# A Mamba-style scan with a ternary-weight FFN on eight cores: a new order of TensorE's first products, diagonal matrices for the convolution taps, and sums and roundings moved between ScalarE and VectorE

## The chip, the cores and the metric
One Trainium2 chip, all 8 cores, one launch. Each core computes 128 of the 1024 rows of the output (4 sequences of 256). The time is device microseconds of the slowest core. The cores exchange nothing.

## What is computed
The reference, cut to what matters (DI 256 channels, DS 16 states, DC 4 taps, DR 8, hidden width H 1024):

```
z = layernorm(x); h = ctx
x_in = in_proj_w @ h                                  # 256 channels
u = silu(causal_conv(x_in, conv_w, 4 taps) + conv_b)
dt_lo, Bm, Cm = split(x_proj_w @ u)                   # 8, 16, 16
delta = softplus(dt_proj_w @ dt_lo + dt_proj_b)
state_t = state_{t-1} * exp(delta_t * A) + (delta_t * u_t) * B_t      # 256 x 16 states
y = (sum_n state * C + D * u) * silu(z)
x1 = x + y
t = layernorm(x1)
linear_bit(a, w, g) = act_quant(rmsnorm(a, g)) @ ternary(w)
ternary(w): s = mean(|w|); round(tanh(w / (s + 1e-8))) * arctanh(s)
out = x1 + linear_bit(silu(linear_bit(t, w1, g1)) * linear_bit(t, w2, g2), w3, g3)
```

## The kernel before
Channels lie on the 128 partitions in two halves (e = 0, 1), time (a window of 256 steps, WIN) along the free dimension. The five engines run streams written out by hand, each in program order, tied by semaphores. No planner sets an order.

**Opening.** SyncE issues the loads on one queue: `head` (channel parameters, the context window and in_proj), `xpw`, `xr`, then five 512 KB halves of w1, w2, w3 (lines 233 to 247). ScalarE issues `small` (line 424). TensorE runs 6 warm-up products of a zero tile (`keep_warm`, 128x512 bf16, line 269); they write a bank that is not read. Then come: the taps of channel half 1 spread over all partitions by a product with a matrix of ones on 8 partitions (line 278); the input projection of half 0 (282); dt_proj times the dt rows of x_proj, two products with 8 rows of contraction (285); and the convolution of half 1 as four products of `w4` (tap times in_proj, made by VectorE at line 689) with the shifted context (290). An f32 product runs as two passes, so the profile counts two instructions for one product. Half 0 goes another way: ScalarE scales it with the last tap (436), VectorE adds the three other taps (698). ScalarE copies the dt weights (439) and takes the silu of both halves (441, 443), after which the product of line 299 gives the argument of softplus and VectorE starts with `relu` at line 713. Before that VectorE takes the statistics of `xr` for z (705, 708).

**Softplus and scans.** ScalarE and VectorE make delta for each half (`softplus`, lines 732 to 742). ScalarE copies C out (459), SyncE stores it to DRAM and reads it back on all partitions (250, 254, `crow`). VectorE takes one sum of |w| (line 786) and then 16 scans (751), one per unit of (pair of states, channel half). Beside them ScalarE makes the decays (467) and five sums of |w| (430), TensorE the B products (342) and the sum over states (353), GpSimd the diagonal matrices of B (571), z's normalisation (586 to 595) and the products with C (`times_c`, 606). Scan k of a pair g of 3 or more waits for `times_c` of pair g - 3. The mean of |w| (376) waits for all six sums.

**Behind the scans.** `w_inv` on VectorE (765), then ScalarE's tanh of w1 in two halves, of w2 and of w3 (`w_tanh`, 498). VectorE gates, adds x, takes the layernorm and quantises (799 to 824), TensorE transposes (388), ScalarE moves the result to bf16 (`xq`, 527 and 530). VectorE rounds the weights (`w_round`, 771), TensorE makes gate and up in quarters (399), ScalarE takes silu (535), VectorE multiplies (`hidden`, 834) and applies g3 with GpSimd (843, 656), then the largest magnitude (848), the scale f3 (855) and `hq` (858; the fourth quarter on ScalarE, 546). Half of w3 is rounded by VectorE, half by ScalarE in two steps (521, 523). After TensorE's transposes (412) ScalarE copies three quarters of `hqt` (549) and VectorE one (863); then the last product (418), `ob` (868) and the store.

Of the kernel before, what the change touches and what calls it, by code (L numbers as in the profile page):

```python
# [7 lines left out]
ALU = mybir.AluOpType  # L8
# [32 lines left out]
C_CONVB = C_CONVW + DC  # L41
# [8 lines left out]
R_TAPS = R_DTW + DI  # L50
R_END = R_TAPS + DC * P

# [4 lines left out]
BANK_TAPS = 7  # L57
# [20 lines left out]
def build(nc, out, head, x_rows, x_own, small, xproj_w, w1, w2, w3, g12, g3):  # L78
    with ExitStack() as stack:
# [12 lines left out]
        ones = sb("ones", [DR, P])  # L92
# [17 lines left out]
        w4 = sb("w4", [P, DC, P])  # L110
# [83 lines left out]
        warm_ready ones_ready mean_ready ident_ready nhalf_ready epsw_ready decay_zero small_consts  # L194
        in_done taps_ps w4_done conv1_done wdt_ps wdt_done conv_init conv_tap u0_done u1_done dt_done c_ps c_copied
# [8 lines left out]
        so_done w_lifted hq_done hq_act o_done out_done""".split()  # L204
# [716 lines left out]
```

## Time and profile before

| what | us |
|---|---|
| median of 3 runs | 60.19 |
| lowest, highest of the runs | 59.74, 60.47 |
| the profiled execution's own time | 59.97 |
| its span on the slowest core (core 6), first to last instruction | 57.4 |
| spans of the other cores | 54.0 to 57.4 |
| busy: TensorE, VectorE, ScalarE, GpSimd | 47.4, 40.4, 41.3, 26.9 |

The time is taken around the program and is 2.57 us more than the span of the slowest core. Durations below are those of the profiled execution. In the timeline, instructions of one line that follow each other are merged: start, total, engine, line, and the count after x; what stands in brackets is the idle time of the engine before them and what ended it.

### The profile page before, as it was taken

What the parts mean: (1) busy time and instruction counts of PE and PEld (TensorE: products, weight loads), DVE (VectorE), ACT (ScalarE), POOL (GpSimd) and SP (SyncE); (2) the same over time, 40 slices, a digit from 0 to 9 for tenths busy, and PEclk for the clock granted to TensorE, in tenths of its full rate; (3) what the DMA queues carried; (4) which work ended last, traced back from release to release, by engine and by line L of the source; (5) the groups of instructions that cost most, each with busy time, mean ns of one, the idle gap of its engine ahead of it and who ended that gap; (6) DMA issues with size and microseconds to landing.
All of it is one profiled execution on the core that took longest, in us unless ns stands there. A gap on an engine that the chain in (4) does not pass through costs nothing.

```text
span 57.4 us, 792 instructions; the slowest of 8 cores (54.0 to 57.4 us)
## 1 busy us (share of the span) xinstructions
PE 47.4 (83%) x218; PEld 31.5 (55%) x218; DVE 40.4 (70%) x79; ACT 41.3 (72%) x85; POOL 26.9 (47%) x57
## 2 busy tenths in 40 slices
PE   3999999999983899997999993998994095998900
PEld 1330557777951588874888881894422073445500
DVE  1000469000899999999999999997998927989430
ACT  0800126029497779999999999998999988799600
POOL 5004000000004488649999958498287606883000
PEclk9999999999999999999999999999999999999999
DMA  0694898996000089999970000000000000000002
GB/s 0 142 287 139 215 351 248 304 303 243 21 0 6 0 46 214 266 359 225 323 303 17 6 0 0 0 0 0 0 0 0 0 0 0 6 0 0 0 0 91
DMA packets 3108, 5.90 MB, mean 103 GB/s; under 512 B 392, under 2 KB 1944, under 8 KB 3104
## 3 DMA queue, kind: packets, MB, share of 16 engines
q1 hardware_dynamic: 3088, 5.83, 36.5%
q10 hardware_dynamic: 16, 0.03, 0.4%
q8 instruction: 1, 0.02, 0.1%
q14 instruction: 3, 0.02, 0.1%
HBM read 5.72 MB, written 0.14 MB: 102 GB/s over the span
## 4 chain that ended last, share of the span: by engine, by line
PE 44%; DMA 14%; ACT 13%; DVE 13%; issue 7%; POOL 4%; DVEq 0%; POOLq 0%; ACTq 0%
PE ps L342 13%; DMA crow<-c_rows 11%; ACT wraw L498 9%; PE ps L290 6%; PE ps L269 5%; PE ps L285 3%; PE ps L278 3%; PE ps L299 3%; DVE state L751 3%; DMA c_rows<-cr 2%; PE ps L353 2%; POOL hc L606 2%; DVE amax L848 2%; PE ps L282 2%; PE ps L412 2%
## 5 line engine op out<-in xcount | busy, mean ns | idle before, releaser
L751 DVE TENSOR_TENSOR_SCAN state<-decay,ps 128x512 f32<-128x512 f32 x16 | 17.9, 1195 | 0.0
L342 PE MATMUL ps<-bdiag,dut 128*128 128x256 f32 x64 | 15.5, 385 | 0.9 <-POOL bdiag L571 0.9
L467 ACT ACTIVATE decay<-ndelta,aexp 128x255 f32<-128x255 f32 x32 | 13.6, 503 | 0.0
L342 PEld LDWEIGHTS ps<-bdiag,dut 128*128 128x128 f32 x64 | 11.3, 190 | 3.1 <-POOL bdiag L571 1.5
L571 POOL TENSOR_SCALAR_AFFINE_SELECT bdiag<-bt 128x512 f32<-128x512 f32 x8 | 5.1, 642 | 13.8 <-DVE bt L777 13.1
L606 POOL TENSOR_TENSOR hc<-state,crow 128x512 f32<-128x512 f32 (+1 forms) x8 | 9.6, 1210 | 3.0 <-DVE state L751 1.7
L269 PE MATMUL ps<-warm 128*128 128x512 bf16 x36 | 9.6, 422 | 1.0 <-DVE warm L681 1.0
L269 PEld LDWEIGHTS ps<-warm 128*128 128x128 bf16 x36 | 3.7, 106 | 5.2 <-issue 1.1
L498 ACT ACTIVATE wraw<-wraw,w_inv 128x1024 f32<-128x1024 f32 (+1 forms) x4 | 6.0, 1566 | 0.2 <-DVE w_inv L765 0.2
L430 ACT ACTIVATE wq<-wraw 128x1024 bf16<-128x1024 f32 x5 | 5.3, 1054 | 0.0
L353 PE MATMUL ps<-ident,hc 128*128 128x128 f32 x32 | 4.4, 274 | 0.3 <-DVE hc L759 0.3
L353 PEld LDWEIGHTS ps<-ident,hc 128*128 128x128 f32 x32 | 3.7, 141 | 0.9 <-DVE hc L759 0.5
L689 DVE TENSOR_TENSOR w<-hd,ps 128x512 f32<-128x512 f32 x1 | 0.7, 690 | 4.7 <-PE ps L278 4.7
L713 DVE TENSOR_SCALAR relu<-ps,hd 128x256 f32<-128x256 f32 x2 | 1.0, 484 | 4.2 <-PE ps L299 4.2
L399 PE MATMUL ps<-wq,xq 128*128 128x256 bf16 x16 | 2.1, 272 | 2.1 <-ACT xq L527 1.4
L290 PE MATMUL ps<-hd,w 128*128 128x256 f32 (+3 forms) x8 | 3.8, 652 | 0.0
L436 ACT ACTIVATE xc<-ps,hd 128x256 f32<-128x256 f32 x1 | 0.6, 565 | 4.3 <-PE ps L282 4.3
L771 DVE TENSOR_SCALAR wq<-wraw 128x1024 bf16<-128x1024 f32 x5 | 3.3, 683 | 0.0
L290 PEld LDWEIGHTS ps<-hd,w 128*128 128x128 f32 x8 | 2.5, 330 | 1.2 <-issue 0.7
L399 PEld LDWEIGHTS ps<-wq,xq 128*128 128x128 bf16 x16 | 1.4, 97 | 2.7 <-issue 2.5
L299 PE MATMUL ps<-u,wdt 128*128 128x256 f32 x8 | 2.7, 493 | 0.0
L656 POOL TENSOR_TENSOR hg<-hb,g3b 128x256 f32<-128x256 f32 x2 | 1.4, 728 | 2.5 <-DVE hb L834 2.5
(131 smaller groups left out, 72.4 us busy)
## 6 DMA issues: line engine op xcount, KB each, us to landing
wraw<-w SPq DMA_DIRECT2D x6, 512.0 KB, 8.9
crow<-c_rows SPq DMA_DIRECT2D x2, 512.0 KB, 7.0
g3b<-g SPq DMA_DIRECT2D x1, 512.0 KB, 9.0
hd<-head SPq DMA_DIRECT2D x1, 277.5 KB, 3.2
xr<-x_rows SPq DMA_DIRECT2D x1, 256.0 KB, 4.8
g12b<-g SPq DMA_DIRECT2D x1, 256.0 KB, 8.6
xo<-x_own SPq DMA_DIRECT2D x1, 128.0 KB, 9.2
out<-ob SPq DMA_DIRECT2D x1, 128.0 KB, 1.9
```

Of the source, the lines that this page charges most:

```text
L269: pe.matmul(ps[:, bank, :], warm[:].broadcast_to([P, P]), warm[:].broadcast_to([P, 512]), start=True, stop=True)
L290: last = pe.matmul(ps[:, BANK_IN[1], back:WIN], w4[:, DC - 1 - back, :], ctx[:, 0:WIN - back], start=back == 0, stop=back == DC - 1)
L299: last = pe.matmul(ps[:, BANK_Y[o], 0:WIN], wdt[:, i, o * P:(o + 1) * P], u[:, i, :], start=i == 0, stop=i == NE - 1)
L342: last = pe.matmul(to[:, :, h * P:(h + 1) * P], dut[:, h, e * P:(e + 1) * P], bdiag[:, g, 2 * h:2 * h + 2, :], start=True, stop=True)
L353: last = pe.matmul(ps[:, BANK_Y[e], 0:P], hc[:, g % HBUFS, e, n, :], ident[:], start=False, stop=g == PAIRS - 1 and n == 1, is_transpose=True)
L399: last = pe.matmul(ps[:, (BANK_GATE, BANK_UP)[w][qd], 0:QH], xq[:, 2 * w + kt, :], wq[:, w, at:at + QH], start=kt == 0, stop=kt == 1)
L430: act.activation(wq[:, n, c * WC:(c + 1) * WC], wraw[:, n, c * WC:(c + 1) * WC], ACT.Abs, accum_out=wsum[:, c, n:n + 1]).then_inc(s["wabs_ ...
L467: last = act.activation(decay[:, g % ABUFS, e, n, 1:WIN], ndelta[:, e, 1:WIN], ACT.Exp, scale=aexp[:, a:a + 1])
L498: act.activation(part, part, ACT.Tanh, scale=w_inv[:, n:n + 1]).then_inc(s["wtanh_done"], 1)
L571: pool.affine_select(out=bdiag[:, g], in_=columns.unsqueeze(2).broadcast_to([P, HALVES * 2, P]), compare_op=ALU.is_equal, fill=0.0, base=0 ...
L606: pool.tensor_tensor(hc[:, g % HBUFS, 0:tiles], state[:, g % SBUFS, 0:tiles, :, own], crow[:, 2 * g:2 * g + 2].unsqueeze(1).broadcast_to([ ...
L751: dve.tensor_tensor_scan(state[:, g % SBUFS, e].rearrange("p n l -> p (n l)"), decay[:, g % ABUFS, e].rearrange("p n l -> p (n l)"), ps[:, ...
```

## The change
TensorE gets 8 warm-up products in place of 6, and the order of its first products is new. The product with a matrix of ones, `w4` and the taps in `small` go. The taps of half 1 come in `head`; VectorE multiplies the identity by each tap into `tdiag`, four instructions of 128x128. The input projection is made for half 1 and then half 0; ScalarE copies half 1 to SBUF (`xin1`), and the four products of the convolution take `tdiag` and the shifted `xin1`. The two 8-row products are parted, one before the convolution and one behind it, and so is ScalarE's copy of them. The first half of w1 is loaded second on SyncE's queue. VectorE takes two sums of |w| in place of one: the first behind the taps of half 0, the second in front of the first scan; the aggregation of z's statistics moves to that place too. ScalarE takes four sums, one unit apart from where they stood. Behind the scans, tanh of w3 is taken after the squares of the hidden values; VectorE rounds both halves of w3; ScalarE copies all four quarters of `hqt`; the fourth rounding of w1 and w2 stands ahead of `hidden(0)`.

The diff, cut to its core:

```diff
-        WARM_START, WARM_FFN, WARM_DOWN = 6, 14, 16
-        HQT_ACT, HQT_DVE = (0, 1, 3), (2,)
-        ACT_SUMS = {5: (0, 1), 7: (1, 0), 9: (1, 1), 11: (2, 0), 13: (2, 1)}
-        DVE_SUM = (0, 0)
+        WARM_START, WARM_FFN, WARM_DOWN = 8, 14, 16
+        ACT_SUMS = {6: (1, 0), 8: (1, 1), 10: (2, 0), 12: (2, 1)}
+        DVE_SUMS = ((0, 0), (0, 1))
...
             sp.dma_start(hd[:], head).then_inc(s["ld_head"], 16)
-            sp.dma_start(xpw[:], xproj_w).then_inc(s["ld_proj"], 16)
...
+            load_weights(0, 0)
+            sp.dma_start(xpw[:], xproj_w).then_inc(s["ld_proj"], 16)
             sp.dma_start(xr[:], x_rows.rearrange("(e p) d -> p e d", p=P)).then_inc(s["ld_rows"], 16)
-            load_weights(0, 0)
             load_weights(0, 1)
...
+            pe.wait_ge(s["ld_head"], 16)
+            pe.matmul(ps[:, BANK_IN[1], 0:WIN], hd[:, C_INW + P:C_END], ctx, start=True, stop=True
+                      ).then_inc(s["in1_done"], 1)
+            pe.matmul(ps[:, BANK_IN[0], 0:WIN], hd[:, C_INW:C_INW + P], ctx, start=True, stop=True
+                      ).then_inc(s["in0_done"], 1)
+            def dt_weights(e):
+                pe.matmul(ps[:, BANK_T, e * DI:(e + 1) * DI], sm[:, R_XDT + e * P:R_XDT + (e + 1) * P],
+                          sm[:, R_DTW:R_END], start=True, stop=True).then_inc(s["wdt_ps"], 1)
             pe.wait_ge(s["ld_small"], 16)
-            pe.wait_ge(s["ones_ready"], 1)
-            pe.matmul(ps[:, BANK_TAPS, :], ones[:], sm[:, R_TAPS:R_END], start=True, stop=True
-                      ).then_inc(s["taps_ps"], 1)
-            pe.wait_ge(s["ld_head"], 16)
-            pe.matmul(ps[:, BANK_IN[0], 0:WIN], hd[:, C_INW:C_INW + P], ctx, start=True, stop=True
-                      ).then_inc(s["in_done"], 1)
-            for e in range(NE):
-                last = pe.matmul(ps[:, BANK_T, e * DI:(e + 1) * DI], sm[:, R_XDT + e * P:R_XDT + (e + 1) * P],
-                                 sm[:, R_DTW:R_TAPS], start=True, stop=True)
-            last.then_inc(s["wdt_ps"], 1)
-            pe.wait_ge(s["w4_done"], 1)
+            dt_weights(0)
+            pe.wait_ge(s["xin1_done"], 1)
             for back in range(DC):
-                last = pe.matmul(ps[:, BANK_IN[1], back:WIN], w4[:, DC - 1 - back, :], ctx[:, 0:WIN - back],
+                pe.wait_ge(s["tdiag_done"], back + 1)
+                last = pe.matmul(ps[:, BANK_CONV, back:WIN], tdiag[:, DC - 1 - back, :], xin1[:, 0:WIN - back],
                                  start=back == 0, stop=back == DC - 1)
             last.then_inc(s["conv1_done"], 1)
             pe.wait_ge(s["wdt_done"], 1)
+            dt_weights(1)
             for o in range(NE):
                 for i in range(NE):
                     if o == 0:
+                        pe.wait_ge(s["wdt_done"], i + 1)
...
-            act.wait_ge(s["in_done"], 1)
+            act.wait_ge(s["in1_done"], 1)
+            act.activation(xin1[:], ps[:, BANK_IN[1], 0:WIN], ACT.Copy).then_inc(s["xin1_done"], 1)
+            act.wait_ge(s["in0_done"], 1)
             act.activation(xc[:], ps[:, BANK_IN[0], 0:WIN], ACT.Identity, bias=hd[:, C_CONVB:C_CONVB + 1],
                            scale=hd[:, C_CONVW + DC - 1:C_CONVW + DC]).then_inc(s["conv_init"], 1)
-            act.wait_ge(s["wdt_ps"], 1)
-            act.activation(wdt[:].rearrange("p e o -> p (e o)"), ps[:, BANK_T, :], ACT.Copy).then_inc(s["wdt_done"], 1)
+            def copy_wdt(e):
+                act.wait_ge(s["wdt_ps"], e + 1)
+                act.activation(wdt[:, e, :], ps[:, BANK_T, e * DI:(e + 1) * DI], ACT.Copy).then_inc(s["wdt_done"], 1)
+            copy_wdt(0)
             act.wait_ge(s["conv_tap"], DC - 1)
             act.activation(u[:, 0, :], xc[:], ACT.Silu).then_inc(s["u0_done"], 1)
             act.wait_ge(s["conv1_done"], 1)
-            act.activation(u[:, 1, :], ps[:, BANK_IN[1], 0:WIN], ACT.Silu, bias=hd[:, C_CONVB + 1:C_CONVB + 2]
+            act.activation(u[:, 1, :], ps[:, BANK_CONV, 0:WIN], ACT.Silu, bias=hd[:, C_CONVB + 1:C_CONVB + 2]
                            ).then_inc(s["u1_done"], 1)
+            copy_wdt(1)
...
             w_tanh(0, slice(HH, H))
-            for n in (1, 2):
-                w_tanh(n)
+            w_tanh(1)
...
-            w_round(2, 1, 1)
+            w_tanh(2)
             act.wait_ge(s["f3_done"], 1)
...
-            for qd in HQT_ACT:
+            for qd in range(4):
...
-            dve.memset(ones[:], 1.0).then_inc(s["ones_ready"], 1)
...
-            dve.wait_ge(s["taps_ps"], 1)
-            dve.tensor_tensor(w4[:], hd[:, C_INW + P:C_END].unsqueeze(1).broadcast_to([P, DC, P]),
-                              ps[:, BANK_TAPS, :].rearrange("p (k o) -> p k o", k=DC), ALU.mult
-                              ).then_inc(s["w4_done"], 1)
+            dve.wait_ge(s["ident_ready"], 2)
+            for back in range(DC):
+                w = C_CONVW + 2 * DC - 1 - back
+                dve.tensor_scalar(tdiag[:, DC - 1 - back, :], ident[:], hd[:, w:w + 1], None, ALU.mult
+                                  ).then_inc(s["tdiag_done"], 1)
...
+            def sum_abs(n, c):
+                dve.wait_ge(ld_w[n][c], 16)
+                dve.tensor_reduce(wsum[:, c, n:n + 1], wraw[:, n, c * WC:(c + 1) * WC], AX, ALU.add,
+                                  apply_absolute_value=True).then_inc(s["wabs_dve"], 1)
+            sum_abs(*DVE_SUMS[0])
             dve.wait_ge(s["ld_rows"], 16)
             for e in range(NE):
                 dve.bn_stats(zst[:, e, :], xr[:, e, :]).then_inc(s["zst_done"], 1)
-            for e in range(NE):
-                dve.wait_ge(s["zst_done"], e + 1)
-                dve.bn_aggr(zmv[:, e, :], zst[:, e, :]).then_inc(s["zmv_done"], 1)
...
-                dve.wait_ge(s["wtanh_done"], n + 2)
+                dve.wait_ge(s["wtanh_done"], part + 1 if n == 0 else n + 2)
...
             softplus(1)
-            n, c = DVE_SUM
-            dve.wait_ge(ld_w[n][c], 16)
-            dve.tensor_reduce(wsum[:, c, n:n + 1], wraw[:, n, c * WC:(c + 1) * WC], AX, ALU.add,
-                              apply_absolute_value=True).then_inc(s["wabs_dve"], 1)
+            for e in range(NE):
+                dve.wait_ge(s["zst_done"], e + 1)
+                dve.bn_aggr(zmv[:, e, :], zst[:, e, :]).then_inc(s["zmv_done"], 1)
+            sum_abs(*DVE_SUMS[1])
             for k in range(len(UNITS)):
...
-            hidden(0)
             w_round(1, 1)
-            for qd in range(1, 4):
+            for qd in range(4):
                 hidden(qd)
...
             w_round(2, 0)
-            for qd in HQT_DVE:
-                dve.wait_ge(hqt_ps[qd], 1)
-                dve.tensor_scalar(hqt[:, 2 * qd:2 * qd + 2, :].rearrange("p c t -> p (c t)"), ps[:, BANK_HQ[qd], 0:QH], MAGIC,
-                                  None, ALU.subtract).then_inc(hqt_done[qd], 1)
+            w_round(2, 1)
...
-    params = np.concatenate([tiles(L0_xattn_A_log), tiles(L0_xattn_D), conv_w[:P],
+    params = np.concatenate([tiles(L0_xattn_A_log), tiles(L0_xattn_D), tiles(conv_w),
```

## Rows read from the trace of the kernel before

**Rows 1.** Cores, the first and the last in rank: span and mean granted TensorE clock
```profile
core 0: 54.0 us, clock 0.968
...
core 6: 57.4 us, clock 1.000
```

**Rows 2.** Chain that ended last, core 6: start us, us, what
```profile
18.45 7.29 DMA crow<-c_rows
...
36.16 0.98 PE ps L342 x4
```

**Rows 3.** Timeline of core 6, opening: start, us, engine, line, operation, count, idle before
```profile
0.98 2.74 PE L269 MATMUL ps<-warm 128*128 128x512 bf16 x6 [0.98 <-DVE warm L681]
...
3.68 2.07 PE L278 MATMUL ps<-sm,ones 8*128 8x512 f32 x2
4.51 0.72 POOL L565 TENSOR_SCALAR ddiag<-ident,hd 128x128 f32<-128x128 f32 x2 [2.97 <-DMA hd<-head]
...
5.68 1.22 PE L282 MATMUL ps<-hd 128*128 128x256 f32 x2
...
7.01 0.56 ACT L436 ACTIVATE xc<-ps,hd 128x256 f32<-128x256 f32 x1 [4.30 <-PE ps L282]
7.60 1.51 DVE L698 SCALAR_TENSOR_TENSOR xc<-ps,hd,xc 128x255 f32<-128x255 f32 x3 [1.05 <-ACT xc L436]
...
8.83 3.76 PE L290 MATMUL ps<-hd,w 128*128 128x256 f32 x8
...
9.04 0.74 DVE L705 BATCH_NORM_STATS2 zst<-xr 128x6 f32<-128x256 f32 x2
...
12.63 0.47 ACT L443 ACTIVATE u<-ps,hd 128x256 f32<-128x256 f32 x1 [2.79 <-PE ps L290]
...
14.14 0.48 DVE L713 TENSOR_SCALAR relu<-ps,hd 128x256 f32<-128x256 f32 x1 [4.14 <-PE ps L299]
```

**Rows 4.** Timeline of core 0, opening
```profile
3.65 1.12 PE L278 MATMUL ps<-sm,ones 8*128 8x512 f32 x2
...
4.71 0.70 PE L282 MATMUL ps<-hd 128*128 128x256 f32 x2
...
11.01 0.48 DVE L713 TENSOR_SCALAR relu<-ps,hd 128x256 f32<-128x256 f32 x1 [2.51 <-PE ps L299]
```

**Rows 5.** One stretch of core 0: busy time per engine, then granted clock, DMA share, GB/s
```profile
8.00:9.00 1.00, 1.00 (x4) 0.81 (x3) 0.50 (x3) 0.07 (x1) 0.00 (x0) 0.50 0.94 311
```

**Rows 6.** Timeline of core 6, VectorE: statistics, sum and scans
```profile
9.70 0.30 DVE L708 BATCH_NORM_AGGREGATE zmv<-zst 128x2 f32<-128x6 f32 x2
...
19.73 1.21 DVE L786 TENSOR_REDUCE wsum<-wraw 128x1 f32<-128x1024 f32 x1
20.86 17.88 DVE L751 TENSOR_TENSOR_SCAN state<-decay,ps 128x512 f32<-128x512 f32 x16
```

**Rows 7.** DMA issues of core 6: queue, count, KB each, median us to landing
```profile
wraw<-w SPq DMA_DIRECT2D x6, 512.0 KB, 9.4
```

**Rows 8.** Timeline of core 6, the part behind the scans
```profile
39.45 5.98 ACT L498 ACTIVATE wraw<-wraw,w_inv 128x1024 f32<-128x1024 f32 x4 [0.25 <-DVE w_inv L765]
...
43.66 0.70 PE L388 MATMUL ps<-ident,tq 128*128 128x128 f32 x4 [0.78 <-DVE tq L824]
43.79 1.88 DVE L771 TENSOR_SCALAR wq<-wraw 128x1024 bf16<-128x1024 f32 x3
...
45.33 0.45 ACT L527 ACTIVATE xq<-ps,negm 128x256 bf16<-128x256 f32 x1
...
46.87 0.42 DVE L834 TENSOR_TENSOR hb<-sg,ps 128x256 f32<-128x256 f32 x1 [1.20 <-ACT sg L535]
...
49.98 1.22 DVE L848 TENSOR_REDUCE amax<-hg 128x1 f32<-128x1024 f32 x1
...
52.77 1.20 ACT L549 ACTIVATE hqt<-ps,negm 128x256 bf16<-128x256 f32 x3
...
54.53 0.48 DVE L868 SCALAR_TENSOR_TENSOR ob<-ps,so,x 128x256 f32<-128x256 f32 x1 [0.87 <-PE ps L418]
```

More of the change, by code:

```diff
@@ L40 @@
 C_CONVW = C_D + NE
-C_CONVB = C_CONVW + DC
+C_CONVB = C_CONVW + NE * DC
 C_DTB = C_CONVB + NE
@@ L49 @@
 R_DTW = R_XDT + DI
-R_TAPS = R_DTW + DI
-R_END = R_TAPS + DC * P
+R_END = R_DTW + DI
 BANK_IN = (0, 1)
 BANK_T = 2
-BANK_TAPS = 7
+BANK_CONV = 7
 BANK_Y = (3, 4)
@@ L91, in build @@
         sm = sb("sm", [DR, R_END])
-        ones = sb("ones", [DR, P])
         xpw = sb("xpw", [P, NE, BC])
@@ L108, in build @@
         ddiag = sb("ddiag", [P, NE, P])
-        w4 = sb("w4", [P, DC, P])
+        tdiag = sb("tdiag", [P, DC, P])
+        xin1 = sb("xin1", [P, WIN])
         wdt = sb("wdt", [P, NE, DI])
@@ L193, in build @@
         names = """ld_head ld_small ld_proj ld_rows ld_own ld_g c_stored stored
-        warm_ready ones_ready mean_ready ident_ready nhalf_ready epsw_ready decay_zero small_consts
-        in_done taps_ps w4_done conv1_done wdt_ps wdt_done conv_init conv_tap u0_done u1_done dt_done c_ps c_copied
+        warm_ready mean_ready ident_ready nhalf_ready epsw_ready decay_zero small_consts
+        in0_done in1_done xin1_done tdiag_done conv1_done wdt_ps wdt_done conv_init conv_tap u0_done u1_done dt_done c_ps c_copied
         bt_ps bt_done abs_done fold_done relu_done ex0_done ex1_done ln_done one_done above_done below_done delta_done du_done
@@ L203, in build @@
         hg_pool hg_dve ssq_done ms_done r3_done rr3_done amax3_done am3_done rcp3_done f3max_done f3_done
-        so_done w_lifted hq_done hq_act o_done out_done""".split()
+        so_done hq_done hq_act o_done out_done""".split()
         s = {n: sem(n) for n in names}
@@ L373, in _ @@
                     pe.wait_ge(s["wabs_done"], len(ACT_SUMS))
-                    pe.wait_ge(s["wabs_dve"], 1)
+                    pe.wait_ge(s["wabs_dve"], len(DVE_SUMS))
                     for c in range(CHUNKS):
@@ L512, in _ @@
             w_tanh(0, slice(HH, H))
-            for n in (1, 2):
-                w_tanh(n)
-            def w_round(n, part, lifted):
-                act.wait_ge(s["small_consts"], 2)
-                act.wait_ge(s["wtanh_done"], n + 2)
-                src, dst = to_round(n, part)
-                act.activation(src, src, ACT.Identity, bias=posm[:, 0:1]).then_inc(s["w_lifted"], 1)
-                act.wait_ge(s["w_lifted"], lifted)
-                act.activation(dst, src, ACT.Identity, bias=negm[:, 0:1]).then_inc(wq_done[n][part], 1)
+            w_tanh(1)
             act.wait_ge(s["tqt_ps"], 1)
@@ L884 @@
     xw, conv_w = np.asarray(L0_xattn_x_proj_w), np.asarray(L0_xattn_conv_w)
-    params = np.concatenate([tiles(L0_xattn_A_log), tiles(L0_xattn_D), conv_w[:P],
+    params = np.concatenate([tiles(L0_xattn_A_log), tiles(L0_xattn_D), tiles(conv_w),
                              tiles(L0_xattn_conv_b), tiles(L0_xattn_dt_proj_b)], axis=1)
     in_w = np.asarray(L0_xattn_in_proj_w).T
-    taps = np.zeros((DR, DC * P), np.float32)
-    taps[0] = conv_w[P:].T.reshape(-1)
     shared = {
-        "small": np.concatenate([xw[:DR], np.asarray(L0_xattn_dt_proj_w).T, taps], axis=1),
+        "small": np.concatenate([xw[:DR], np.asarray(L0_xattn_dt_proj_w).T], axis=1),
         "xproj_w": tiles(xw[DR:].T).reshape(P, NE, -1),
```

## The prediction

> **What bounds the kernel now.** I read the list of cores first: core 6 sets the time with 57.4 us, core 0 ends after 54.0 [rows 1]. One program runs on both, so I laid their timelines side by side. The difference stands in the opening. On core 0 the product with the matrix of ones takes 1.12 us and the input projection 0.70; on core 6 the same two take 2.07 and 1.22 [rows 3, 4]. VectorE's first relu starts at 11.01 on core 0 and at 14.14 on core 6, 3.13 us of the 3.4 between the spans. So core 6 runs its opening at the lower of TensorE's levels (1.2 GHz) and core 0 at 2.4. The granted clock is not to be trusted alone here: it reads 1.000 on core 6, while core 0 shows a fall that is recorded, 0.50 from 8 to 9 us [rows 1, 5]. What the engine did before: both cores ran the six warm-ups, full height, for 2.74 us [rows 3]. After them cores 0, 3 and 5 were fast, the five others not. Core 6 then went on with 8-row products and one of full height and stayed slow; it stayed slow through the four full-height convolution products (eight passes in 3.76 us from 8.83, 0.47 each, against 0.245 for a pass of the same form later [rows 2, 3]) and was fast behind them. Core 0, fast, fell to 0.50 after the same 8-row products. In both, 8-row products do not hold or raise the clock as full-height ones do.
>
> Behind relu the path is VectorE's. On core 6 the sum of |w| starts at 19.73, the scans follow at 20.86 and run 17.88 us for 16 without a gap [rows 6]; the first scan starts 6.72 us after relu. So whatever the opening gains reaches the scans in full, unless the transfer of C is late. Behind the scans w_inv frees the tanhs, four from 39.45 for 5.98 us, and only when the last, of w3, is over does ScalarE make xq at 45.33, though TensorE had the first of the transposed halves some 0.35 us after 43.66 [rows 8]. ScalarE bounds there.
>
> **The opening after the change.** Eight warm-ups at 2.74 / 6 = 0.46 us end at 0.98 + 3.65 = 4.6. `head` is there at 4.51, when GpSimd starts on it [rows 3]; that it is now followed by a weight chunk instead of small transfers I cost at 0, bounds -0.2 and +0.5. The two projections follow at once, then one 8-row product, then taps of full height. TensorE thus does full-height work without a break from 0.98 to 5.9 (fast) or 7.0 (slow): 4.9 to 6.0 us, where 2.7 sufficed on three cores and 3.8 on the rest. I expect each core to become fast between 3.7 and 7.0, the exact moment differing from core to core, and to stay so.
>
> Fast from 4.6 on: projection of half 1 from 4.6; a reader follows the start of such a product by 0.8 (0.70 and 0.1), so xin1 is copied from 5.4 to 5.9. Half 0 starts 0.6 later; xc from 6.0 takes 0.56, the three taps of VectorE 1.51 [rows 3], to 8.15, u0 to 8.6. The first 8-row product (half the columns of the 1.12 us one [rows 4]) ends at 6.4. Eight convolution passes at 0.98 / 4 = 0.245 [rows 2] last 2.0, to 8.4; u1 (0.47) runs from 8.6 to 9.1. The second 8-row product goes beside it, its copy (0.4, half of 512 columns) ends at 9.5. From the last operand to relu it took 14.14 - 13.10 = 1.04 us [rows 3]; I take 1.0. Relu at 10.5.
>
> Fast only at 7.0: half 0 is read at 4.6 + 1.15 + 1.33 = 7.1 (the row has 1.22 busy for such a product, 0.07 of it drain; 1.33 is 7.01 - 5.68), 1.1 later than above, and relu comes at 11.5 or so. The slowest of eight counts: I take 11.2, a gain of 14.14 - 11.2 = 2.9 us, bounds 2.6 and 3.6.
>
> tdiag costs four VectorE instructions behind `head`. No row has the form; between 0.17 and 0.37 each (GpSimd's two of that size take 0.72 [rows 3]), together 0.7 to 1.5. The first is needed at 6.4, when nothing waits for VectorE: 0. The sum in front, 1.21, and the statistics, 0.74 [rows 3, 6], follow the taps: 8.15 + 1.95 = 10.1 against relu at 10.5 (11.2 against 11.5 on the late core). TensorE covers them by 0.3 to 0.4; without that cover they would cost up to 1.95. I count 0, provided the chunk of w1 has landed by 8.15. Such chunks take 9.4 us in the median [rows 7], but that is six of them sharing the queue; this one goes second, at 1.2, behind 277 KB. Landed between 4.5 and 10.6, I take 7.6.
>
> **Up to the scans.** The two aggregations, 0.30 [rows 6], now stand behind the second softplus on the path: +0.3. The second VectorE sum stands where the one before stood: 0. ScalarE loses one sum, about 1 us, but the scans already run without a gap and w_inv is VectorE's: 0, bounds 0 and -0.3. The scans: 0.
>
> **Behind the scans.** The tanh of w3 is a third of the 5.98 us: without it ScalarE is free at 39.45 + 3.99 = 43.4, and xq starts with the transposes at 44.05 rather than 45.33: 1.28 gained. VectorE's three roundings (1.88 from 43.79) and the fourth end at 46.3; hidden(0) starts there and not at 46.87, and the others follow with no rounding between. Four at 0.4 end at 47.9, VectorE's two products with g3 at 0.4 (hidden(0) took 0.42 [rows 8]) at 48.7, so the largest magnitude starts 1.3 us before 49.98. GpSimd's part of it is no longer behind the rounding either. The squares end at 48.7, tanh of w3 (2.0) at 50.7, f3 is ready at 50.3, so ScalarE's hq(3) is 0.4 late; before, the second step of ScalarE's rounding stood in its way in the same manner. ScalarE copies hqt four times: 3 took 1.20 from 52.77 [rows 8], now four from 51.3 take 1.6, to 52.9 against 53.97. VectorE's two roundings of w3 (0.63 each) end at 52.5, beside that. Gain 1.1, bounds 0.6 and 1.4.
>
> Sum, against the execution's own 59.97: -2.9 + 0.3 - 1.1 = -3.7, so 56.2. The median of the runs was 0.22 higher, so this may read 56.4 against it; I stay with 56.2.
>
> The Trainium skill (TensorE: Matmul & The Clock Gate, Part 1: The HAM clock gate) has it that "the default state is throttled, and activity releases the throttle", activity being how busy the engine has been. By that rule core 6, busy without a break from 0.98 us, should have become fast long before 12 us whatever the height of its products; the trace disagrees for five cores, and I go by the trace. Taken strictly the rule leaves the order and height of products without effect, and this change would bring only what the first rival below gives.
>
> **Rivals.**
> (a) *The clock does not follow.* It rises as late as before on some core. For it: five cores did not rise after 2.74 us of the very products of which two more are added. Against it: core 6 rose after 3.8 us of full-height work. Then: projections 4.6 to 6.9, 8-row product to 7.9, convolution 3.76 to 11.7, u1 12.2, the second 8-row product's copy at 13.2, relu 14.2. No gain in the opening: 59.97 + 0.3 - 1.1 = 59.2.
> (b) *C is late.* The transfer of crow took 7.29 us on core 6, issued at relu + 4.3 [rows 2]. The seventh scan needs times_c of pair 0 (line 606, one of 1.27 us) done by relu + 7.0 + 6.7, so crow has 8.1 us. It was met before by about half a microsecond. If all eight cores, now in step, fetch at once and need 9 to 10 us, the scans stop for 1 to 2: 57.5.
> (c) *The weight chunk is late, and the sum in front of it blocks relu.* VectorE is in program order: behind the waiting sum stand the statistics, relu and with it all of softplus. If it lands at the median, 1.2 + 9.4 = 10.6, relu comes at 10.6 + 1.95 = 12.6: 59.97 - 1.5 + 0.3 - 1.1 = 57.6. From a landing at 13.0 on the kernel is slower than before, at 14.2 by 2%: 61.2. For it: five chunks are in flight, and all eight cores load. Against: only 277 KB stand ahead.
> (d) *It does what it says and all cores are fast by 5.* Relu 10.5, tail 1.3: 59.97 - 3.6 + 0.3 - 1.3 = 55.4. It lies in the forecast's own range.
>
> **How the numbers follow.** The forecast with (d) 0.72, (a) 0.10, (b) 0.11, (c) 0.07, of which 0.02 beyond the point where it is slower by 2%. Range 55.2 to 58.2: the forecast's own, the bounds of opening and tail, is 55.2 to 57.0; (b) and most of (c) lie in the rest; (a) is outside. Two per cent, about what a measurement of this kernel can tell from no change, is 1.2 us. Faster 0.88, within 0.10, which is (a), slower 0.02.
>
> **What would show it.** The two input projections, then the convolution in 2.0 to 2.5 us on every core; relu at 10.5 to 11.5 on the slowest; statistics done ahead of relu with TensorE the releaser; first scan 7.0 us behind relu and 16 scans in 17.9; spans of the cores within 1.5 us; xq 1.3 us earlier against the end of the scans and ob 1.1. I am wrong in the main step if a core's convolution still takes 3.7 us, and in the cover if relu is released by a DMA or starts right behind the statistics; wrong in the second part if scans show gaps while `times_c` waits for crow.

## The result and the profile after

The changed kernel took 55.95 us in the median of four runs (55.31 to 56.50), the kernel before 60.13 on the same chip (59.74 to 60.47, four runs): a ratio of 0.927, 95% interval 0.9165 to 0.9376. It is faster, by 4.2 us; 56.2 was predicted. Medians are taken over all executions, ratios and their intervals over the undisturbed ones, so the two need not agree. The profiled execution, 56.5, is the longest of the four. Its list of cores, span and mean granted clock:

```profile
core 0: 53.4 us, clock 1.000
core 1: 54.8 us, clock 0.969
core 2: 53.2 us, clock 1.000
core 3: 53.9 us, clock 1.000
core 4: 53.2 us, clock 1.000
core 5: 52.5 us, clock 0.957
core 6: 52.5 us, clock 0.997
core 7: 53.1 us, clock 0.961
```

Against [rows 1] the spans have closed up: 52.5 to 53.9, and one core that stands out, core 1 with 54.8. What lies around the slowest span was 2.57 us in the profiled execution of before (59.97 - 57.4) and is 1.7 here. I had left it at 2.57, so my 56.2 meant a span of 53.7.

**The opening.** Core 3 is the one whose relu comes last. Its timeline (start, duration, engine, line, operation; in brackets the idle time before and who ended it):

```profile
4.37 1.06 PE L275 MATMUL ps<-hd 128*128 128x256 f32 x2
5.22 1.06 PE L277 MATMUL ps<-hd 128*128 128x256 f32 x2
6.21 0.89 PE L282 MATMUL ps<-sm 8*128 8x256 f32 x2
7.03 1.99 PE L290 MATMUL ps<-xin,tdiag 128*128 128x256 f32 x8
8.35 1.21 DVE L706 TENSOR_REDUCE wsum<-wraw 128x1 f32<-128x1024 f32 x1
9.48 0.74 DVE L712 BATCH_NORM_STATS2 zst<-xr 128x6 f32<-128x256 f32 x2
10.85 0.48 DVE L717 TENSOR_SCALAR relu<-ps,hd 128x256 f32<-128x256 f32 x1 [0.63 <-PE ps L301]
```

The projections still run at the lower level (1.06 us each; core 1 had the second in 0.60), but the rise falls inside the 8-row product, and the eight passes of the convolution take 1.99 us where core 6 of before took 3.76 [rows 3]. They take 1.98 or 1.99 on every core. Relu starts between 9.43 and 10.85; before, core 6 stood at 14.14 and core 2 at 14.21. Sum and statistics end 0.63 us ahead of it, and TensorE releases it.

**The scans.** On core 3 they start at 17.71, 6.86 us behind relu (6.72 before), and run 17.87 without a gap. Not on core 1, whose scans started at 16.89, earlier than core 3's. VectorE, GpSimd and TensorE of core 1, in order of time:

```profile
22.69 1.27 POOL L606 TENSOR_TENSOR hc<-state,crow 128x512 f32<-128x512 f32 x1 [3.04 <-DMA crow<-c_rows]
23.91 0.64 POOL L571 TENSOR_SCALAR_AFFINE_SELECT bdiag<-bt 128x512 f32<-128x512 f32 x1
24.09 3.44 DVE L755 TENSOR_TENSOR_SCAN state<-decay,ps 128x512 f32<-128x512 f32 x3 [0.43 <-POOL hc L606]
24.59 1.34 PE L344 MATMUL ps<-bdiag,dut 128*128 128x256 f32 x4 [1.92 <-POOL bdiag L571]
26.59 3.85 PE L344 MATMUL ps<-bdiag,dut 128*128 128x256 f32 x12
29.02 7.89 DVE L755 TENSOR_TENSOR_SCAN state<-decay,ps 128x512 f32<-128x512 f32 x7 [1.50 <-ACT decay L477]
```

C landed at 22.69, after GpSimd had waited 3.04 us. The seventh scan waits 0.43 for times_c of pair 0. Behind that times_c stands the next diagonal of B (line 571) on the same queue, so TensorE has nothing to do for 1.92 us, and then this happens to the clock (core 1 by stretch: busy time of PE, PEld, DVE, ACT and POOL, and last the granted clock, DMA share and GB/s):

```profile
23.00:25.00 2.00, 0.41 (x2) 0.38 (x3) 1.57 (x2) 2.00 (x6) 2.00 (x3) 1.00 1.14 292
25.00:26.00 1.00, 1.00 (x6) 0.75 (x5) 1.00 (x2) 1.00 (x4) 1.00 (x2) 0.69 0.89 181
26.00:28.00 2.00, 2.00 (x8) 1.73 (x7) 1.53 (x2) 2.00 (x5) 2.00 (x3) 0.50 0.78 301
28.00:29.00 1.00, 1.00 (x5) 0.80 (x4) 0.00 (x0) 1.00 (x3) 1.00 (x2) 0.60 0.00 0
```

TensorE was busy 0.41 of 2 us, then it falls to the lower level (0.50 of 2.4 GHz) and makes twelve passes of its products with B in 3.85 us, so the tenth scan, at 29.02, waits another 1.50. The row names a decay as releaser, but ScalarE's last decays before it had ended at 28.50, so by the timeline the operand that came last was B. The two stalls are 1.93 us. GpSimd waited for C on cores 2, 3, 4 and 7 too (1.6 to 3.0 us), with no gap of the scans from it. Cores 5 and 7 lose 0.41 and 0.44 behind the first scan, where the row names TensorE as the releaser.

**Behind the scans**, core 3 again, against [rows 8]:

```profile
41.11 0.47 ACT L527 ACTIVATE xq<-ps,negm 128x256 bf16<-128x256 f32 x1 [0.74 <-PE ps L390]
43.17 1.46 DVE L838 TENSOR_TENSOR hb<-sg,ps 128x256 f32<-128x256 f32 x4
44.06 1.59 POOL L656 TENSOR_TENSOR hg<-hb,g3b 128x256 f32<-128x256 f32 x2 [1.97 <-DVE hb L838]
44.55 1.38 DVE L846 TENSOR_TENSOR hg<-hb,g3b 128x256 f32<-128x256 f32 x2
45.97 1.22 DVE L851 TENSOR_REDUCE amax<-hg 128x1 f32<-128x1024 f32 x1
47.54 0.21 DVE L858 TENSOR_SCALAR f<-rcp,f3max 128x1 f32<-128x1 f32 x1 [0.15 <-POOL f3max L670]
48.73 1.57 ACT L549 ACTIVATE hqt<-ps,negm 128x256 bf16<-128x256 f32 x4 [0.35 <-PE ps L414]
50.79 0.48 DVE L868 SCALAR_TENSOR_TENSOR ob<-ps,so,x 128x256 f32<-128x256 f32 x1 [0.92 <-PE ps L420]
```

Measured from the end of the last scan (38.74 before, 35.58 now): xq 6.59 and now 5.53, the largest magnitude 11.24 and 10.39, f 12.83 and 11.96, ob 15.79 and 15.21. The gain of 1.06 at xq has shrunk to 0.58 at ob. Two places take from it. The first is the products with g3, which on core 6 of the kernel before stood one behind the other:

```profile
47.77 1.41 POOL L656 TENSOR_TENSOR hg<-hb,g3b 128x256 f32<-128x256 f32 x2 [2.66 <-DVE hb L834]
49.19 0.75 DVE L843 TENSOR_TENSOR hg<-hb,g3b 128x256 f32<-128x256 f32 x2
```

VectorE's two took 0.75 there and take 1.38 now, since GpSimd's two run beside them from 44.06. They start 1.48 us earlier than before (8.97 behind the last scan against 10.45), and the largest magnitude only 0.85. The second place is hqt: ScalarE copies four (1.57 us) where it copied three (1.20), 0.37 us more, starting 1.2 behind f in both.

Sum for core 1, from core 6 of before (relu, way to the scans, stalls, tail): 57.4 - (14.14 - 10.03) + 0.14 + 1.93 - 0.58 = 54.8.

### The profile page after: what moved, and what is told of

Same layout as the page of the kernel before. It is cut to its first block, busy times and chain, and to the rows that moved or that the text cites. A ratio compares the mean times of both kernels' runs of the same rounds, so it can differ in the third digit from the quotient of the medians.

```text
span 54.8 us, 798 instructions; the slowest of 8 cores (52.5 to 54.8 us)
## 1 busy us (share of the span) xinstructions
PE 45.4 (83%) x220; PEld 30.7 (56%) x220; DVE 42.7 (78%) x82; ACT 39.3 (72%) x84; POOL 26.6 (49%) x57
## 4 chain that ended last, share of the span: by engine, by line
PE 44%; DVE 21%; DMA 18%; ACT 4%; POOL 4%; issue 4%; DVEq 0%; POOLq 0%
PE ps L344 16%; DMA crow<-c_rows 13%; PE ps L267 7%; DMA c_rows<-cr 5%; PE ps L355 4%; PE ps L290 3%; DVE state L755 3%; PE ps L420 2%; DVE hg L846 2%; POOL hc L606 2%; DVE hb L838 2%; PE ps L282 2%; DVE amax L851 2%; PE ps L301 2%; PE ps L401 2%
## 5 line engine op out<-in xcount | busy, mean ns | idle before, releaser
L344 PE MATMUL ps<-bdiag,dut 128*128 128x256 f32 x64 | 16.9, 408 | 2.5 <-POOL bdiag L571 2.5
L344 PEld LDWEIGHTS ps<-bdiag,dut 128*128 128x128 f32 x64 | 12.3, 204 | 5.0 <-POOL bdiag L571 3.1
L267 PE MATMUL ps<-warm 128*128 128x512 bf16 x38 | 10.5, 434 | 1.0 <-DVE warm L681 1.0
L355 PE MATMUL ps<-ident,hc 128*128 128x128 f32 x32 | 4.9, 294 | 0.3 <-DVE hc L763 0.3
L432 ACT ACTIVATE wq<-wraw 128x1024 bf16<-128x1024 f32 x4 | 4.2, 1040 | 0.0
L690 DVE TENSOR_SCALAR tdiag<-ident,hd 128x128 f32<-128x128 f32 x4 | 1.0, 319 | 3.0 <-DMA hd<-head 3.0
L698 DVE SCALAR_TENSOR_TENSOR xc<-ps,hd,xc 128x255 f32<-128x255 f32 (+2 forms) x3 | 1.4, 481 | 1.3 <-ACT xc L440 1.2
L706 DVE TENSOR_REDUCE wsum<-wraw 128x1 f32<-128x1024 f32 x2 | 2.4, 1196 | 0.0
L301 PE MATMUL ps<-u,wdt 128*128 128x256 f32 x8 | 2.1, 405 | 0.0
L565 POOL TENSOR_SCALAR ddiag<-ident,hd 128x128 f32<-128x128 f32 x2 | 0.8, 410 | 2.6 <-DMA hd<-head 2.6
```

The source lines that it names most:

```text
L267: pe.matmul(ps[:, bank, :], warm[:].broadcast_to([P, P]), warm[:].broadcast_to([P, 512]), start=True, stop=True)
L301: last = pe.matmul(ps[:, BANK_Y[o], 0:WIN], wdt[:, i, o * P:(o + 1) * P], u[:, i, :], start=i == 0, stop=i == NE - 1)
L344: last = pe.matmul(to[:, :, h * P:(h + 1) * P], dut[:, h, e * P:(e + 1) * P], bdiag[:, g, 2 * h:2 * h + 2, :], start=True, stop=True)
L355: last = pe.matmul(ps[:, BANK_Y[e], 0:P], hc[:, g % HBUFS, e, n, :], ident[:], start=False, stop=g == PAIRS - 1 and n == 1, is_transpose=True)
L432: act.activation(wq[:, n, c * WC:(c + 1) * WC], wraw[:, n, c * WC:(c + 1) * WC], ACT.Abs, accum_out=wsum[:, c, n:n + 1]).then_inc(s["wabs_ ...
```

## The experiments

Each kernel is timed beside the kernel before on the same chip. The medians of before were 59.90 (first four), 60.19 (next four) and 60.02 (last four).

**1. The changed kernel again.** No edit.

> The changed kernel once more, as the measure for the others on the same chip. My theory: 55.9 us; relu starts between 9.4 and 10.9 us on all cores, the convolution takes 2.0 us on all, and a core whose C arrives over 7 us after its issue shows gaps in the scans and sets the time. Rival (the late C in the profiled execution was an accident): no gap on any core, and the span is 53.5 or less.

55.49 us in the median of four (55.46 to 56.54), ratio 0.926 (0.916 to 0.937). The slowest span is 53.8, on core 3, beside the 53.7 that the forecast meant. C landed at 22.59 on core 1 and cost a gap of 0.23; TensorE was idle for 1.71 us behind it, as for 1.92 in the profile above, but its granted clock stayed at 1.00 and no second gap followed. Cores 2 and 3 have a gap of 0.38 and 0.44 behind the first scan, with TensorE the releaser and a clock that had fallen. The long stall of C is something that happens on a core in some executions, not part of every one.

**2. The tail as before.** Only the opening is new; tanh of w3 comes ahead of xq, ScalarE rounds half of w3, VectorE copies one of hqt.

```
-            w_tanh(1)
+            for n in (1, 2):
+                w_tanh(n)
...
-            w_tanh(2)
+            w_round(2, 1, 1)
...
-            for qd in range(4):
+            for qd in HQT_ACT:
```

> The changed kernel with the part behind the scans as before. Theory from the two traces: the new part behind the scans is worth 0.6 us (from the last scan's end to ob 15.79 before, 15.21 after), so 0.5 to 0.7 slower than e1. Rival (the prediction's sum): 1.1 slower. A third, that the tanh of w3 in front of xq is hidden: no difference.

56.63 us (55.93 to 57.73), ratio 0.937 (0.925 to 0.949): 0.7 above experiment 1 by the ratios and 1.14 by the medians, and the intervals overlap, so the time alone cannot tell the 0.6 of the trace from the 1.1 of the forecast. From the last scan to ob its profile has 15.78 on cores 2 and 3, as before, and 16.3 to 16.4 on the six others. Core 4 by stretch, the granted clock third from the end:

```profile
42.00:44.00 2.00, 1.85 (x12) 1.29 (x12) 0.91 (x3) 1.48 (x5) 0.00 (x0) 0.73 0.00 0
44.00:46.00 2.00, 1.86 (x8) 0.90 (x8) 1.49 (x5) 1.41 (x5) 1.68 (x3) 0.50 0.01 4
```

The gate and up products in core 4's timeline:

```profile
42.15 3.17 PE L402 MATMUL ps<-wq,xq 128*128 128x256 bf16 x16 [1.42 <-ACT xq L538]
```

And in core 2's:

```profile
42.04 1.47 PE L402 MATMUL ps<-wq,xq 128*128 128x256 bf16 x12 [1.51 <-ACT xq L538]
44.19 0.60 PE L402 MATMUL ps<-wq,xq 128*128 128x256 bf16 x4 [0.68 <-DVE wq L786]
```

TensorE waits for xq in both. On core 4 the clock falls to 0.50 as the products begin, on core 2 it reads 1.00 in every stretch from 30 us on. In all eight cores of experiment 1 the way from the last scan to ob is 15.1 to 15.2. So in these profiles the new tail is worth 0.6 on a core where the old one keeps the clock, and 1.2 where it loses it.

**3. The new order with the six warm-ups of before.**

```
-        WARM_START, WARM_FFN, WARM_DOWN = 8, 14, 16
+        WARM_START, WARM_FFN, WARM_DOWN = 6, 14, 16
```

> The changed kernel with 6 warm-up products in place of 8. If uninterrupted full-height work is what raises the clock and the new order gives it anyway, the slowest core's relu starts at 10.5 to 11.3 and the time is within 0.5 us of e1. If the two more warm-ups do it, some cores run the convolution in 3.7 us, relu starts at 13 or later and the time is 58 to 60.

59.27 us in the median of ten (58.04 to 60.69), ratio 0.985 (0.978 to 0.991). Two more warm-up products are worth 3.8 us in the median; of the two outcomes written down before the run it is the second. TensorE on core 0:

```profile
0.98 2.74 PE L267 MATMUL ps<-warm 128*128 128x512 bf16 x6 [0.98 <-DVE warm L681]
4.20 1.22 PE L275 MATMUL ps<-hd 128*128 128x256 f32 x2 [0.48 <-DMA hd<-head]
6.21 1.22 PE L282 MATMUL ps<-sm 8*128 8x256 f32 x2
7.36 3.76 PE L290 MATMUL ps<-xin,tdiag 128*128 128x256 f32 x8
12.20 3.78 PE L301 MATMUL ps<-u,wdt 128*128 128x256 f32 x8
```

The warm-ups end at 3.7, `head` lands 0.48 us later, and the core goes through its convolution in 3.76 us: relu at 14.31, where [rows 3] have 14.14. It is still at the lower level in the eight passes from 12.20 (3.78 us), behind 2.1 and 3.8 us of full-height products with 8-row ones between, where core 6 of before rose behind 1.2 and 3.8 us of them [rows 3]. Four of the eight cores have a convolution of 3.76 us, after a pause of 0.48 to 0.82 for `head`; the four fast ones (1.98 or 1.99) paused 0 to 0.48. In each of the ten executions one to three cores have a span above 56, while the fastest stand at 52. The order alone makes half of the cores of the profile fast and leaves the slowest where it was, and the slowest counts.

**4. The sums of |w| as before**, one on VectorE and five on ScalarE.

```
-        ACT_SUMS = {6: (1, 0), 8: (1, 1), 10: (2, 0), 12: (2, 1)}
-        DVE_SUMS = ((0, 0), (0, 1))
+        ACT_SUMS = {5: (0, 1), 7: (1, 0), 9: (1, 1), 11: (2, 0), 13: (2, 1)}
+        DVE_SUMS = ((0, 0),)
```

> The changed kernel with one sum of |w| on VectorE (in front of the scans) and five on ScalarE, as before. Theory: both the sum in front and the fifth on ScalarE are covered, so within 0.2 us of e1. Rival (the sum in front of the statistics holds up relu): relu up to 0.4 earlier, and 0.4 faster. Rival on the other side (ScalarE is the bound of the scans): gaps in the scans, up to 1 us slower.

55.81 us (55.27 to 56.60), ratio 0.929 (0.919 to 0.939): not to be told from experiment 1. Where the fifth sum runs makes no difference; the 0 of the forecast holds within some 0.5 us. Its profile has the long stall again, on core 0 (span 54.9, the slowest of that execution): C landed at 23.17, the scans lose 1.02 for it and then 0.31 and 0.85 for TensorE, which had been idle for 2.51 us and ran at a granted clock of 0.50 to 0.57 from 25 to 28.

**5. The kernel before with eight warm-ups.** The one number changed in `before`, 6 to 8.

> The kernel before with 8 warm-up products in place of 6 and nothing else. Theory (8-row products do not hold the clock): more cores are fast at 4.6, but they fall again during the 8-row products as core 0 did, and the ones product starts 0.9 later; slowest relu 11.9 to 14.5, time 58.5 to 60.5. Rival (the number of warm-ups does it): convolution in 2.0 to 2.2 us on all cores, time 57.0.

60.44 us (60.06 to 61.07), ratio 1.011 (1.002 to 1.020). Warm-ups alone bring nothing. TensorE on core 0, which was fast for the 8-row products:

```profile
4.50 1.28 PE L278 MATMUL ps<-sm,ones 8*128 8x512 f32 x2
6.34 1.13 PE L285 MATMUL ps<-sm 8*128 8x256 f32 x4
7.40 2.95 PE L290 MATMUL ps<-hd,w 128*128 128x256 f32 x8
```

It loses the clock inside the convolution (2.95 us, not 2.0), as four more do; their relus start at 11.7 to 12.0. Cores 1, 2 and 5 stay slow throughout (relu at 14.6 to 14.7) and set 58.2. Eight full-height warm-ups did not bring them up once 8-row products followed.

**6. The 8-row products made 128 rows high.** In `before` both operands are padded with rows of zeros, so that the results stay and only the height changes.

```
-        sm = sb("sm", [DR, R_END])
-        ones = sb("ones", [DR, P])
+        sm = sb("sm", [P, R_END])
+        ones = sb("ones", [P, P])
...
+            act.wait_ge(s["sm_zero"], 1)
```

> The kernel before with the 8-row products made 128 rows high: the rows below the eight are zeros, and the load of small waits for a memset, which makes it some 0.5 us later. Same products, same order, same 6 warm-ups. Theory (height is what counts): all cores fast by 7 us, slowest relu 11 to 12, time 57.0 to 57.8. Rival (height does not matter, or zero rows count no more than missing ones): convolution in 3.7 us on most cores as before, relu at 14 to 14.8, time 60 to 60.7.

61.2 us in the median of six (60.3 to 61.9), without a ratio. The convolution is fast on all cores (1.89 to 2.47 us), but `small` landed between 5.4 and 7.9, behind the memset for which its load waits, and relu came between 12.9 and 15.05. The 57.0 to 57.8 us expected were missed. Inconclusive in time: the edit brought a wait of its own.

**7. The diagonals of B ahead of the first times_c** on GpSimd, in the changed kernel.

```
+            for g in range(4, 7):
+                b_diagonal(g)
...
-                b_diagonal(g)
+                if g == 5:
+                    b_diagonal(7)
```

> The changed kernel with GpSimd's diagonal matrices of B for groups 4 to 6 ahead of its first product with C. Theory (the second, larger gap in the scans comes from B matrices queued behind the product that waits for C): on a core with late C only a gap of up to 0.5 is left, and the granted clock does not fall in the scans; 0.3 to 1.0 faster than the changed kernel. Rival (clock and gap have another cause, or late C costs little in most executions): no difference.

55.44, 55.63, 58.86 and 58.92 us, ratio 0.926 (0.918 to 0.934): the gain of 0.3 to 1.0 us over the changed kernel did not come. In each of the two long ones exactly one core has some 57 us and the others 52 to 54, as spans in experiment 3 have. The profile has a core on which C was late again, core 7. Its scans:

```profile
24.79 11.22 DVE L758 TENSOR_TENSOR_SCAN state<-decay,ps 128x512 f32<-128x512 f32 x10 [0.46 <-POOL hc L606]
```

And GpSimd's first times_c, two in one row:

```profile
23.39 2.50 POOL L606 TENSOR_TENSOR hc<-state,crow 128x512 f32<-128x512 f32 x2 [1.31 <-DMA crow<-c_rows]
```

C landed 5.8 us behind the start of the scans, as on core 1 above, and the scans lose 0.46 us instead of 1.93. On core 0 it was 6.0 us, and they lose 0.60. TensorE was busy 3.99 of the 4 us from 25 on core 7, at a granted clock of 1.00. With the diagonals queued behind times_c, a second loss followed on two cores (first wait 0.43 and 1.02: core 1 above, core 0 of experiment 4) and not on four (first wait 0.23 to 0.34: core 1 of experiment 1, cores 3 and 4 of experiment 4, core 6 of experiment 12), where the clock read 1.00. So three quarters of core 1's stall, 1.50 of 1.93, was not the wait for C but what stood behind it: the diagonals, TensorE, and with it the clock. That the edit prevents this is what these few cores suggest; they are too few to show it.

**8. C's transfers ahead of a chunk of w3** on SP's queue.

```
-            load_weights(2, 0)
...
+            load_weights(2, 0)
```

> The changed kernel with the first half of w3 loaded behind C instead of ahead of it. Theory (C's store waits behind weight transfers): the store lands 1.4 us after its issue in place of 1.4 to 2.5, C's load is issued up to 1 us earlier, GpSimd waits for C less than 1 us on all cores; 0.3 to 1.0 faster than the changed kernel. Rival (the HBM traffic of all cores sets the transfer of C, not the queue): C lands no earlier, no difference.

55.52 us (55.20 to 58.73, the last again with one core at 56.9), ratio 0.924 (0.917 to 0.930). C's store lands 1.40 us after its issue on all eight cores, where it took up to 2.5 in the changed kernel. The theory is borne out in the store alone: GpSimd still waits up to 2.1 us for C, not less than 1, and no difference in time can be told.

**9. Height alone, without the wait of experiment 6.** The input is padded to 32 rows on the way in, the rest zeroed beside the load.

```
-            act.dma_start(sm[:], small).then_inc(s["ld_small"], 16)
+            act.dma_start(sm[0:32, :], small).then_inc(s["ld_small"], 16)
...
+            dve.memset(sm[32:64, :], 0.0).then_inc(s["sm_zero"], 1)
+            dve.memset(sm[64:128, :], 0.0).then_inc(s["sm_zero"], 1)
```

> e6 without its late load: small comes as 32 rows, 24 of them zeros, and two memsets clear the 96 rows below, so nothing waits for a memset. Products, order and 6 warm-ups are those of the kernel before, only 128 rows high. Height theory: no gap on TensorE, every core fast between 3.7 and 8, the convolution in 1.9 to 2.5 us, slowest relu 11.2 to 12.2, time 57.0 to 58.2. Rival (in e6 it was the pause before the products that helped, not their height): convolution in 3.7 us on most cores, 60.

58.72 us (57.92 to 59.00), ratio 0.972 (0.963 to 0.981). Order, number of warm-ups and results are those of before; the edit adds only zeros, but `small` arrives later with them. TensorE on core 2, the slowest:

```profile
4.65 2.08 PE L279 MATMUL ps<-sm,ones 128*128 128x512 f32 x2 [0.93 <-DMA sm<-small]
7.37 1.91 PE L286 MATMUL ps<-sm 128*128 128x256 f32 x4
9.07 2.16 PE L291 MATMUL ps<-hd,w 128*128 128x256 f32 x8
```

And VectorE's relu:

```profile
12.54 0.48 DVE L716 TENSOR_SCALAR relu<-ps,hd 128x256 f32<-128x256 f32 x1 [1.87 <-PE ps L300]
```

The slowest relu is 1.6 us earlier than core 6's; it and the time lie a little above what was expected. Behind products with the same columns, results and order the convolution took 1.89 to 2.16 us on the eight cores at 128 rows, and 2.97 to 3.76 us on the eight cores of the profile of before at 8 rows. One thing moved beside the height: `small` (now 128 KB) left TensorE idle for 0.19 to 1.45 us behind the warm-ups on every core, where in the kernel before only core 3 paused (0.40). Against the pause as the cause, cores 4 and 6 paused least (0.19 and 0.24) and have a convolution of 1.89 us, and in experiment 3 the longer pauses went with the slow convolutions. So height is well supported as the cause; it was not changed by itself.

**10. Experiments 7 and 8 together.** Both edits.

> e7 and e8 together (8 warm-ups). Theory: executions with all cores fast take 55.0 to 55.4; one in five still has a core that stays slow to 13 us and reads 58.7, since nothing here changes the opening. Rival (late C costs nothing in the median): 55.5 as e1 and e8.

55.44 us in the median of six (54.83 to 56.54), ratio 0.921 (0.915 to 0.927). All cores scan without a gap but core 1 (0.43, behind the first scan, with a fallen clock). The same core had `head` latest of all the profiles with eight warm-ups:

```profile
5.34 0.70 PE L275 MATMUL ps<-hd 128*128 128x256 f32 x2 [0.76 <-DMA hd<-head]
```

It was fast all the same: 0.70 for this projection and 1.98 for the convolution. The lowest time of the study is here, but its interval overlaps with that of the changed kernel (0.916 to 0.937): an improvement is not shown.

**11. The same with ten warm-ups.**

```
-        WARM_START, WARM_FFN, WARM_DOWN = 8, 14, 16
+        WARM_START, WARM_FFN, WARM_DOWN = 10, 14, 16
```

> e10 with 10 warm-ups, which end at 5.2 to 5.4 on a slow core, so that no core pauses for head. If the pause between warm-ups and a late head is what leaves one core slow now and then: no execution above 56.5. Cost: the projections start up to 0.9 later on a core that had head at 4.4, so the median is 0 to 0.5 above e10. Rival (the slow core has another cause): executions at 58.7 stay.

55.97 us (55.56 to 56.65, six), ratio 0.933 (0.927 to 0.939). The slow core is absent in its six executions, and in the six of experiment 10 as well, so whether ten warm-ups would keep it away stays open. They cost 0.5 us in the median.

**12. All four products with g3 on VectorE**, none on GpSimd.

```
-        HG_POOL = 2
+        HG_POOL = 0
```

> The changed kernel with all four products with g3 on VectorE, none on GpSimd. If the 1.38 us that VectorE's two took in the changed kernel come from GpSimd running its two beside them, the four take 0.37 to 0.42 each (1.5 to 1.7 together), and the largest magnitude starts within 0.3 us of e1's, counted from the end of the scans. Rival (the products are slow by themselves): 0.69 each, 2.8 together, the magnitude 1.3 later and the time 57.

57.14 us in the median of four (55.67 to 59.09), without a ratio. Two of the four, 57.13 and 57.15, have a core of 55.4 that no profile explains, so the time does not judge the edit. VectorE's products on core 0, where GpSimd has none:

```profile
44.51 1.43 DVE L846 TENSOR_TENSOR hg<-hb,g3b 128x256 f32<-128x256 f32 x4
```

Four take 1.43 us, 0.36 each; beside GpSimd two took 1.38, 0.69 each. The largest magnitude starts 10.29 us behind the last scan against 10.39. So by these rows GpSimd's help is worth nothing up to the largest magnitude: what it takes off VectorE it takes back. The Trainium skill (SBUF — State Buffer, Who interferes with whom) has the rule, that a VectorE instruction with both inputs in SBUF contends with a GpSimd instruction that reads SBUF; the trace agrees with its 0.36 against 0.69.

The run of 59.09 shows the rare slow core as a profile. TensorE on its core 3:

```profile
0.98 3.59 PE L267 MATMUL ps<-warm 128*128 128x512 bf16 x8 [0.98 <-DVE warm L681]
5.09 1.22 PE L275 MATMUL ps<-hd 128*128 128x256 f32 x2 [0.52 <-DMA hd<-head]
8.24 3.76 PE L290 MATMUL ps<-xin,tdiag 128*128 128x256 f32 x8
```

`head` landed later than on the seven other cores (5.09 against 3.7 to 4.4), TensorE stood idle for 0.52 between warm-ups and projection, and the convolution took 3.76 us: relu at 14.21, span 56.7. It looks like experiment 3 with a late load in place of fewer warm-ups. But a late load does not bring it about by itself: the cores with eight warm-ups that paused 0.32 (core 3 of experiment 1), 0.38 (core 2 of experiment 7), 0.47 (core 0 of experiment 8) and 0.76 us (core 1 of experiment 10) all made the convolution in 1.98 or 1.99 us. What decides on which core the clock rises, no run here shows. In the 34 executions that have the new opening and eight warm-ups (the changed kernel and experiments 1, 2, 4, 7, 8, 10 and 12) four had one core above 56; of these only this one has a profile.

## Why the prediction was right, and where not

**The clock in the opening: right in its outcome, with a reading that the runs support and do not isolate.** The forecast rested on the reading that 8-row products do not raise or hold the clock as full-height ones do. Experiment 9 adds height, and with it a pause, and gets a fast convolution on all cores; experiment 5 adds only warm-ups and gets none of the gain; experiment 3 has the order without the warm-ups and keeps 0.6 of 4.4 us in the median. So the two parts of the change work only together. Whether the warm-ups help by the amount of full-height work or by filling the time until `head` is there is not separated: experiment 3 changes both. And neither decides alone: core 0 of experiment 3 stayed at the lower level behind more full-height work than the working held sufficient ("3.8 on the rest"), and four cores with eight warm-ups paused for `head` and were fast.

**The size: slightly low.** The slowest relu was to come at 11.2 and came at 10.85, so -3.3 against core 6 and not -2.9. The rise fell at some 6 to 7 us on core 3 as in the late case of the forecast, but relu was released 0.63 behind the statistics and not pushed by them.

**The cover of the sum and the statistics: right.** They end ahead of relu on core 1 and core 3 (by 0.43 and 0.63), and the chunk of w1 was there. Rival (c) did not show in any profile that I read.

**The aggregations: mis-sized.** +0.3 was predicted, +0.14 measured (6.86 against 6.72). The two take 0.24 (the working had 0.30), and the sum behind them starts 0.16 after the first.

**The tail: the step that failed.** -1.1 was predicted for ob, -0.58 measured on the path. The first half held: xq 1.06 earlier (1.28 predicted). The working then costed VectorE's two products with g3 "at 0.4", the price of hidden(0), 0.42 [rows 8], which reads one of its operands from PSUM and has no product of GpSimd's beside it. In the kernel before VectorE's two started as GpSimd's ended; once the change put them at the same time they took 0.69 each (experiment 12 has 0.36 alone), and the largest magnitude came 0.85 earlier where 1.3 was foretold. And the four copies of hqt begin 1.19 behind f, as before, with TensorE's transposes the releaser in the changed kernel, where the working had 1.0 (51.3 against 50.3). The fourth copy's 0.37 is about what the working had. Experiment 2 puts the gain at 0.7 by the ratios and 1.1 by the medians. It has a part that the forecast did not have: in its profile the old tail behind the new opening loses the clock on six of eight cores. A median near 1.1 therefore does not bear the forecast's step out.

**Rival (a)** (the clock does not follow, 59.2) did happen on one core of one profile, and by the spans on one core each in 4 of 34 executions; these took 58.7 to 59.1 us. It had a chance of 0.10 as the whole outcome; it is instead a rare part of the outcome, and the median does not see it.

**Rival (b)** (C late, a stall of 1 to 2 us) also happened, on core 1 of the profiled execution: 1.93 us. It cost less than the 57.5 foretold, since that core's relu was 0.8 us earlier than the slowest. Its price was read as one wait for C; the trace has 0.43 for that wait, and 1.50 for TensorE's products with B at the lower level.

**What lies around the span** I had as unchanged at 2.57 us. In the kernel before it varied from 1.7 to 2.8 between executions, in the eight of the changed kernel (experiment 1 among them) from 1.7 to 1.8, though with the edits of experiments 2 and 12 it read up to 2.6. Nothing in the traces tells why; about half a microsecond of the measured gain stands there and in no step of mine. That the total came out within 0.3 us of the forecast is in part luck: this half microsecond and the 0.4 that relu gained beyond the forecast stand in for what the tail did not bring and for stalls in the scans.

## What to carry to other kernels

When cores that run the same program differ, lay their timelines side by side before looking for a bound: the slowest of eight sets the time, so a stall or slow clock on one core in some executions is worth as much as a step on all. Fill TensorE from its first instruction until its first real operands with products of full height, and keep the ones with few rows out of the stretch in which the clock is to rise; measure both halves of such a change together, because alone the warm-ups brought nothing here (ratio 1.011) and the order little (0.985). A duration read where two engines take turns is no price for the case in which they run at once.

## What the runs showed of the hardware that I had not expected

- Rows of zeros paid: padding products from 8 to 128 rows made them no faster in themselves (2.08 us for the 512-column one on core 2 of experiment 9, 2.07 on core 6 of before), but the convolution behind them went from up to 3.76 to at most 2.16 us and the kernel gained 2.8%, with the pause named in experiment 9 as what else had moved.
- The mean granted clock reads 0.999 on core 0 of experiment 3, though its eight passes took 3.76 us and not 1.99. In this opening the durations of the passes tell the level, and the mean does not.
- On core 1 of the changed kernel TensorE was busy for 0.41 of the 2 us from 23, and its clock then read 0.69, 0.50 and 0.60 in the stretches from 25 to 29. That cost more, 1.50 us of stall, than the wait that had started it, 0.43.
